# The stage behind the first attention, moved into the attention's units

## Chip, core and metric

The kernel runs on one core of one Trainium2 chip, as one launch. Each time is the device time of one whole run in microseconds (us), from the first instruction to the last. The engines are TensorE (PE in the rows, its weight loads PEld), VectorE (DVE), ScalarE (ACT), GpSimd (POOL) and SyncE (SP), which issues nearly all DMAs (SPq in the rows).

## What is computed

Input x has 8 sequences of 1024 tokens of 256 numbers, all float32. Cut to what matters:

```python
xn = layernorm(x)                                      # 8192 tokens x 256
# branch s: 16 heads of 16, causal, rotary on the input
q, k, v = rope(xn) @ Wq.T, rope(xn) @ Wk.T, xn @ Wv.T
s = softmax(causal(q @ k.T) / 4) @ v @ Wo.T + bo
# branch g: attention, then a mixture of experts
q, k, v = split(rmsnorm(xn, g1) @ w_qkv);  q, k = rope(q), rope(k)      # per head
z = xn + softmax(causal(q @ k.T) / 4) @ v @ w_o
h = rmsnorm(z, g2)
probs = softmax(h @ w_router)                          # 8 experts, top 2 each
# each expert keeps its 320 tokens of largest gate
z[tok] += gate * (relu(h[tok] @ w1[e]) @ w2[e])        # for each expert e
out = x + s * silu(z)
```

## The kernel before

Six stages follow one another, each in a block of its own, with a barrier between two of them. They hand data on through scratch arrays in HBM.

**project** (line 116) takes chunks of 512 tokens (16 chunks, each in four quarters of 128 tokens). It normalizes x, writes xn to HBM, and makes queries, keys and values of both attentions. Per quarter TensorE does: six 128x128 transposes (line 443: xn, its rotated form rx, and xr, which is xn times the root-mean-square factor), the queries and keys of branch g (line 455, two matmuls of 512 columns), the values of both branches (line 462, four of 256), the queries and keys of s (line 468) and transposes of rotated queries and keys (line 478). A float32 matmul appears as two records. The weights are loaded first (line 194). Queries and keys leave as three bfloat16 parts. A loop runs over five of the batches; the rest is written out.

**attend** (line 540) handles 64 units, a unit being one sequence and four heads of one branch. Units 0 to 31 are branch g, 32 to 63 branch s. A unit has nine steps of four heads. On TensorE a step holds four score tiles (line 670, three PSUM banks in rotation, each read by ScalarE's Exp, line 740), two groups of "maxima" matmuls (lines 629 and 647, for a later unit, reduced by VectorE, line 767), and in steps 1, 4, 6 and 8 the products with the values (line 687). The order is written out by hand. In step 6 a row of maxima goes through ScalarE (line 722) to SBUF, and SP writes it by three DMAs (line 598) into the query buffer of the next unit, whose first score waits for it. SP's order in a unit is: 13 loads for the unit three ahead (line 585: six bands of 16 partitions each for queries and keys, band 0 on partitions 0 to 15, band 1 on 16 to 31, and so on; line 587: values), the store of the unit's result (line 592), the three row DMAs. The result yo has, per head, 16 rows of sums and one row of the softmax denominator, not divided.

**block_mid** (line 901) is the stage behind the first attention. For each 128 tokens of branch g it transposes yo (849), takes reciprocals and multiplies (878, 881), transposes back (858), multiplies by w_o (867), adds xn to give z (1043), norms it (1050 to 1063), transposes h (1000) and makes router logits (1008). It writes z and h.

**route** picks tokens, **experts** gathers rows of h, computes, and adds into z. **finish** (line 1480) does the same transposes and division for branch s, multiplies by Wo, and computes the output, quarter by quarter, with two buffers for each load.

Of the kernel before, what the change touches and what calls it, by code (L numbers as in the profile page):

```python
# [48 lines left out]
def apart(engine, sem, value, passed):  # L49


    engine.wait_ge(sem, value)
    engine.sem_inc(passed, 1)


def looped(engine, count, body):


    body(0)
    with engine.Fori(1, count) as i:  # L60
        body(i)
# [8 lines left out]
def over_quarters(engine, step, first, loop_end, end):  # L70

    def turn(b):
        for half in range(2):
            def chunk(d, half=half):
                bb, hh = b + (half + d) // 2, (half + d) % 2
                return (bb, hh, 2 * bb + hh) if not isinstance(b, int) or 0 <= bb < B else None  # L80

            for q in range(4):
                step(chunk, q)

    for b in range(first, 1):
        turn(b)
    with engine.Fori(1, loop_end) as b:  # L87
        turn(b)
    for b in range(loop_end, end):
        turn(b)  # L90
# [22 lines left out]
NORM_STEPS = 4  # L113


def project(nc, x, w_main_t, w_qkv, g1, rope_main, rope_head, identity, xn_d, qk_d, v_d):
    with ExitStack() as ctx:
# [4 lines left out]
        w1 = sb("w1", [P, KC, 3 * E])  # L122
        w2 = sb("w2", [P, KC, 3 * E])
        g1c = sb("g1c", [P, KC])
        ident = sb("ident", [P, P])
# [4 lines left out]
        xr = [sb(f"xr{n}", [P, CT, E]) for n in range(2)]  # L130
# [10 lines left out]
        rrms = sb("rrms", [P, CT])  # L141
        neghalf = sb("neghalf", [P, CT])
        xt = [sb(f"xt{n}", [P, 3, KC, CH]) for n in range(2)]
# [22 lines left out]
        roped, rx_ready, xr_ready = sem("roped"), sem("rx_ready"), sem("xr_ready")  # L166
# [14 lines left out]
        def run(engine, step):  # L181
            over_quarters(engine, step, -1, B - 2, B + 1)

        with nc.Block() as block:

            @block.sync
            def _(sp):
                for dst, src in ((w1[:, :, :], w_main_t.rearrange("(k p) n -> p k n", p=P)),
                                 (w2[:, :, :], w_qkv.rearrange("(k p) n -> p k n", p=P)),
# [38 lines left out]
                run(sp, step)  # L228
# [7 lines left out]
            def _(pool):  # L236
# [8 lines left out]
                for n in range(2):  # L245
                    nc.gpsimd.memset(vst[n][:, :, :, :, HD + 1:VW], 0.0).then_inc(vconst, 1)
                    nc.gpsimd.memset(vst[n][:, :, :, :, HD:HD + 1], 1.0).then_inc(vconst, 1)
# [7 lines left out]
                def step(chunk, q):  # L255
# [13 lines left out]
                    if chunk(2):  # L269
# [5 lines left out]
                        elif q == 1:  # L275
                            at_least(pool, xr_ready, c)
                            pool.wait_ge(var_ready, 2 * c + 2)
                            nc.gpsimd.tensor_tensor(out=rrms[:, :], in0=ms[:, :], in1=neghalf[:, :],
# [4 lines left out]
                run(pool, step)  # L283

            @block.vector
            def _(dve):
                def scale_weights():
                    dve.wait_ge(w_in, 16 * 6)
# [3 lines left out]
                    dve.wait_ge(w_ready, KC)  # L292

                    nc.vector.tensor_scalar(w1[:, :, 0:E], w1[:, :, 0:E], 0.25, None, ALU.mult).then_inc(w_ready, 1)
                    nc.vector.tensor_scalar(w2[:, :, 0:E], w2[:, :, 0:E], 0.25, None, ALU.mult).then_inc(w_ready, 1)

                def norms(b, half, c, q):
# [28 lines left out]
                    elif q == 2:  # L326
                        if isinstance(c, int) and c == 0:
                            scale_weights()

# [9 lines left out]
                def rotate(half, c, t):  # L339
# [8 lines left out]
                    if t == 0:  # L348
                        at_least(dve, turned_done, CT * (c - 1))
                    dve.wait_ge(qk_done, s + 1)  # L350
                    nc.vector.tensor_tensor(ra_v, qk, cos, ALU.mult)
                    nc.vector.tensor_tensor(rb_v[:, :, 0::2], qk[:, :, 1::2], sin[:, :, 0::2], ALU.mult)
                    nc.vector.tensor_tensor(rb_v[:, :, 1::2], qk[:, :, 0::2], sin[:, :, 1::2],
                                            ALU.mult).then_inc(qk_read, 1)
# [21 lines left out]
                run(dve, step)  # L376

            @block.scalar
            def _(act):
                act.wait_ge(vconst, 4)  # L380
# [10 lines left out]
                def step(chunk, q):  # L391
                    if q == 3 and chunk(2):

                        _, half, c = chunk(2)
                        at_least(act, flipped, CT * (c - 1))
                        act.wait_ge(rsq, 2 * c + 2)
# [1280 lines left out]
```

## Time and profile before

| | us |
|---|---|
| median of three runs | 2981.94 |
| lowest, highest | 2981.54, 2985.2 |
| the profiled execution | 2978.94 |
| its span, first to last instruction | 2977.2 |
| busy: TensorE, VectorE | 2625.4 (88%), 2167.5 (73%) |
| busy: ScalarE, GpSimd | 1632.4 (55%), 737.7 (25%) |

The profile describes one execution. Busy time overlaps between engines, so it does not add up to the span. The time of a stage is the distance between the first DMA issues of two blocks, since each block begins by having SP load its constants. A row of the timeline has start, duration, engine, line, operation and tiles, and in brackets the engine's idle time before it and what ended it.

### The profile page before, as it was taken

What the parts mean: (1) busy time and instruction counts of PE and PEld (TensorE: products, weight loads), DVE (VectorE), ACT (ScalarE), POOL (GpSimd) and SP (SyncE); (2) the same over time, 40 slices, a digit from 0 to 9 for tenths busy, and PEclk for the clock granted to TensorE, in tenths of its full rate; (3) what the DMA queues carried; (4) which work ended last, traced back from release to release, by engine and by line L of the source; (5) the groups of instructions that cost most, each with busy time, mean ns of one, the idle gap of its engine ahead of it and who ended that gap; (6) DMA issues with size and microseconds to landing.
All of it is one profiled execution on the core that took longest, in us unless ns stands there. A gap on an engine that the chain in (4) does not pass through costs nothing. (4 is left out here: it accounts for less than half of the span.)

```text
span 2977.2 us, 50278 instructions
## 1 busy us (share of the span) xinstructions
PE 2625.4 (88%) x17882; PEld 1397.3 (47%) x17882; DVE 2167.5 (73%) x3458; ACT 1632.4 (55%) x3171; POOL 737.7 (25%) x912
## 2 busy tenths in 40 slices
PE   6999994899999999999999999999998892147967
PEld 4666661344444444444444444444443781135656
DVE  6988875677777777777777777777773676694156
ACT  3655551477777777777777777777776220000222
POOL 4555543121122112112112211211221110002623
PEclk9999995899999999999999999999999995556989
DMA  5888888565765665676566567556650881002588
GB/s 166 226 235 244 238 219 157 78 88 94 106 93 95 100 106 88 95 108 91 94 102 97 94 97 108 89 94 105 94 93 23 277 276 29 0 0 63 122 287 285
DMA packets 372129, 376.32 MB, mean 126 GB/s; under 512 B 44672, under 2 KB 292736, under 8 KB 371936
## 3 DMA queue, kind: packets, MB, share of 16 engines
q1 hardware_dynamic: 365552, 359.62, 58.9%
q0 software_dynamic: 6384, 14.11, 2.1%
q8 instruction: 123, 2.02, 0.3%
q14 instruction: 70, 0.57, 0.1%
HBM read 217.77 MB, written 154.27 MB: 125 GB/s over the span
## 5 line engine op out<-in xcount | busy, mean ns | idle before, releaser
L767 DVE TENSOR_REDUCE b_block_max<-b_sm 128x8 f32<-128x1024 f32 x1152 | 1332.8, 1216 | 391.3 <-PE b_sm L647 390.6
L740 ACT ACTIVATE b_probs<-b_st 128x512 f32<-128x512 f32 x2304 | 1222.0, 613 | 500.4 <-PE b_st L670 482.8
L670 PE MATMUL b_st<-b_qs,b_ks 99*128 99x512 bf16 (+3 forms) x3072 | 749.1, 327 | 18.9 <-DMA b_qs<-b_mrows 13.1
L629 PE MATMUL b_sm<-b_ks,b_qs 96*128 96x512 bf16 (+3 forms) x3072 | 713.7, 332 | 32.5 <-DMA b_ks<-qk_scratch 26.1
L798 POOL TENSOR_SCALAR_AFFINE_SELECT b_probs<-b_probs 128x1024 f32<-128x1024 f32 (+1 forms) x320 | 293.0, 916 | 1261.0 <-ACT b_probs L740 1261.0
L687 PE MATMUL b_acc<-b_probs,b_vv 128*32 128x512 f32 (+3 forms) x6144 | 548.6, 490 | 1.1 <-POOL b_probs L798 1.1
L629 PEld LDWEIGHTS b_sm<-b_ks,b_qs 96*128 96x128 bf16 x3072 | 265.1, 98 | 381.1 <-DVE b_block_max L767 135.3
L670 PEld LDWEIGHTS b_st<-b_qs,b_ks 99*128 99x128 bf16 x3072 | 267.9, 97 | 368.4 <-issue 185.3
L647 PE MATMUL b_sm<-b_mask,b_neg_ident 128*128 128x256 bf16 (+1 forms) x1280 | 327.1, 256 | 0.0
L687 PEld LDWEIGHTS b_acc<-b_probs,b_vv 128*32 128x32 f32 x6144 | 168.0, 109 | 242.1 <-issue 202.0
L647 PEld LDWEIGHTS b_sm<-b_mask,b_neg_ident 128*128 128x128 bf16 x1280 | 125.7, 98 | 53.0 <-issue 3.1
L1443 ACT ACTIVATE e_xet<-e_ps,e_g2c 128x320 f32<-128x320 f32 x16 | 7.6, 525 | 254.7 <-PE e_ps L1403 254.7
L468 PE MATMUL a_ps<-a_xt,a_w 128*128 128x512 f32 x256 | 122.0, 599 | 13.1 <-DVE a_main_rest L363 13.1
L455 PE MATMUL a_ps<-a_w,a_xt 128*128 128x512 f32 x256 | 122.5, 601 | 0.0
L462 PE MATMUL a_ps<-a_w,a_xt 128*128 128x256 f32 x512 | 121.6, 380 | 0.0
L462 PEld LDWEIGHTS a_ps<-a_w,a_xt 128*128 128x128 f32 x512 | 97.9, 191 | 41.3 <-issue 31.2
L1166 PE MATMUL d_ps<-d_hits,d_ones 128*128 128x24 f32 x30 | 9.3, 398 | 104.1 <-DVE d_hits L1245 104.1
L252 POOL TENSOR_TENSOR a_main_parts<-a_main_rest,a_main_parts 128x512 bf16<-128x512 f32 x64 | 74.4, 1162 | 79.6 <-ACT a_main_parts L389 79.6
L252 POOL TENSOR_TENSOR a_turned_parts<-a_turned_rest,a_turned_parts 128x512 bf16<-128x512 f32 x64 | 88.5, 1383 | 15.5 <-ACT a_turned_parts L389 15.5
L1373 POOL DMA_INDIRECT e_xe<-h_scratch,gather_row x24 | 23.2, 967 | 264.9 <-POOLq L1143 254.0
L892 ACT COPY c_out_ynt<-c_ps 128x256 f32<-128x256 f32 x64 | 23.8, 373 | 115.5 <-PE c_ps L858 115.5
L892 ACT COPY f_out_ynt<-f_ps 128x256 f32<-128x256 f32 x64 | 23.7, 372 | 113.2 <-PE f_ps L858 111.8
(184 smaller groups left out, 2737.4 us busy)
## 6 DMA issues: line engine op xcount, KB each, us to landing
b_qs<-qk_scratch SPq DMA_DIRECT2D x384, 128.0 KB, 6.7
b_ks<-qk_scratch SPq DMA_DIRECT2D x384, 128.0 KB, 7.2
v_scratch<-a_vst SPq DMA_DIRECT2D x128, 256.0 KB, 3.6
b_vv<-v_scratch SPq DMA_DIRECT2D x64, 512.0 KB, 11.0
y_scratch<-b_yo SPq DMA_DIRECT2D x64, 512.0 KB, 12.1
qk_scratch<-a_main_parts SPq DMA_DIRECT2D x128, 192.0 KB, 3.0
qk_scratch<-a_turned_parts SPq DMA_DIRECT2D x128, 192.0 KB, 3.3
c_out_yt<-y_scratch SPq DMA_DIRECT2D x16, 1024.0 KB, 7.1
```

The source lines that it names most:

```text
L252: nc.gpsimd.tensor_tensor(out=parts[q % 2][:, 2, :], in0=rest[q % 2][:, :], in1=parts[q % 2][:, 1, :], op=ALU.subtract).then_inc(lo, 1)
L455: last = nc.tensor.matmul(ps[:, 4, :], xt[half][:, 2, k, tok], w2[:, k, 0:2 * E], start=(k == 0), stop=(k == KC - 1))
L462: last = nc.tensor.matmul(ps[:, 5, a * E:(a + 1) * E], xt[half][:, src, k, tok], w[:, k, 2 * E:3 * E], start=(k == 0), stop=(k == KC - 1))
L468: last = nc.tensor.matmul(ps[:, 6, :], w1[:, k, q * P:(q + 1) * P], xt[half][:, 1, k, :], start=(k == 0), stop=(k == KC - 1))
L629: return nc.tensor.matmul(out[:, col:col + n], qs[r][0:SROWS, h, t * P:(t + 1) * P], ks[r][0:SROWS, h, first:first + n], start=start, stop ...
L647: last = nc.tensor.matmul(diagonal, neg_ident[:, :], mask[:, 0:diagonal.shape[1], :], start=False, stop=True, skip_group_check=True)
L670: last = nc.tensor.matmul(st[:, uses % BANKS, col:col + w], ks[r][0:MASK_TERM, h, j * P:(j + 1) * P], qs[r][0:MASK_TERM, h, 512 * (half + ...
L687: last = nc.tensor.matmul(acc[VW * h:VW * (h + 1), 512 - w:512], vv[u % RING][:, j, VW * h:VW * (h + 1)], probs[(STEPS * u + of) % PBUFS][ ...
L740: nc.scalar.activation(probs[n % PBUFS][:, h, :], st[:, uses % BANKS, :], ACT.Exp).then_inc(st_read, 1)
L767: nc.vector.tensor_reduce(to, of, AX.X, ALU.max).then_inc(sm_read, 1)
L798: nc.gpsimd.affine_select(out=at, in_=at, compare_op=ALU.is_ge, fill=0.0, base=0, pattern=pattern, channel_multiplier=-1).then_inc(mask_do ...
L892: self.nc.scalar.copy(self.ynt[t % 2][:, :, :], self.ps[:, 2 + t % 2, 0:KC * P].rearrange("p (k t) -> p k t", k=KC)).then_inc(self.ynt_rea ...
```

## The change

- `block_mid` and its helper `HeadsOut` are gone. Their work for 256 tokens (a "slot") is done in each of the attention units 7 to 38: two tiles of 128 tokens, in steps 2 and 5.
- The result of a unit is moved by SP from yo into `pair_y`, where two units (eight heads) share 128 partitions. The denominators go to HBM (`den_d`), come back as one 128x64 tile, are inverted by one VectorE instruction per pair of units, stored, and read back by eight DMAs that repeat each row over 16 partitions. GpSimd multiplies (four pieces a pair). The normalized result `yn_d` is stored; both branches use it.
- A tile on TensorE is now two matmuls with 264 columns: 256 of w_o and 8 of w_o times the router weights. It takes one more use of the three score banks. ScalarE copies it and squares it (with a sum), GpSimd adds xn and the part of the logits that comes from xn.
- `project` no longer makes xr. The root-mean-square factor is applied after the products (in VectorE's rotation, in ScalarE's copy of the values). Per quarter there are four transposes, two matmuls for the values with 512 columns, and two new ones with 8 columns for the logits of xn. It loads five more weights, and multiplies w_o by the router weights before the first chunk. Its loop is written out.
- z and its copy for the gather (`h_d`) are stored without the norm; `route` computes the norm factors of all tokens at once (one GpSimd power on 128x64) and multiplies logits and gates by them.
- The six bands of queries and keys lie on every sixth partition: band 0 on partitions 0, 6, 12, up to 90.
- `finish` loads the normalized result (512 KB a chunk in place of 1024), has no transposes, three buffers, and works on whole chunks.

On TensorE, one quarter of project in the middle of the stage (a_xn, a_rx, a_xr are the three forms of the tokens, a_xt their transposes, a_w and a_wv weights, a_wr router weights). Before:

```order
L443 MATMUL a_ps<-a_ident,a_xn 128x128 x2
L443 MATMUL a_ps<-a_ident,a_rx 128x128 x2
L443 MATMUL a_ps<-a_ident,a_xr 128x128 x2
L455 MATMUL a_ps<-a_w,a_xt 128x512 x2
L462 MATMUL a_ps<-a_w,a_xt 128x256 x4
L468 MATMUL a_ps<-a_xt,a_w 128x512 x2
L478 MATMUL a_ps<-a_ident,a_qkr 128x128 x4
```

After:

```order
L465 MATMUL a_ps<-a_ident,a_xn 128x128 x2
L465 MATMUL a_ps<-a_ident,a_rx 128x128 x2
L477 MATMUL a_ps<-a_w,a_xt 128x512 x2
L483 MATMUL a_ps<-a_wv,a_xt 128x512 x2
L491 MATMUL a_ps<-a_wr,a_xt 128x8 x2
L498 MATMUL a_ps<-a_xt,a_w 128x512 x2
L508 MATMUL a_ps<-a_ident,a_qkr 128x128 x4
```

Two transposes went, two matmuls of 8 columns came, and four of 256 columns became two of 512.

On TensorE, step 2 of an attention unit after the change (b_st are score banks, b_sm the maxima, b_yt the normalized result):

```order
L824 MATMUL b_st<-b_qs,b_ks 128x256 x2
L783 MATMUL b_sm<-b_ks,b_qs 128x512
L783 MATMUL b_sm<-b_ks,b_qs 128x384
L783 MATMUL b_sm<-b_ks,b_qs 128x128
L801 MATMUL b_sm<-b_mask,b_neg_ident 128x256
L824 MATMUL b_st<-b_qs,b_ks 128x256 x2
L854 MATMUL b_st<-wo_routed,b_yt 128x264 x2
L824 MATMUL b_st<-b_qs,b_ks 128x256 x2
```

The same place before:

```order
L670 MATMUL b_st<-b_qs,b_ks 128x256 x2
L629 MATMUL b_sm<-b_ks,b_qs 128x512
L629 MATMUL b_sm<-b_ks,b_qs 128x384
L629 MATMUL b_sm<-b_ks,b_qs 128x128
L647 MATMUL b_sm<-b_mask,b_neg_ident 128x256
L670 MATMUL b_st<-b_qs,b_ks 128x256 x4
```

The two matmuls of a tile stand between the second and the third head's scores; nothing else moved.

SP's queue from the loads of one unit to the row of maxima (b_qs, b_ks, b_vv are queries, keys, values). Before:

```order
L585 DMA b_qs<-qk_scratch 16x4x1024
L585 DMA b_ks<-qk_scratch 16x4x1024
L587 DMA b_vv<-v_scratch 128x8x128
L592 DMA y_scratch<-b_yo 128x1024
L598 DMA b_qs<-b_mrows 1x32x128 x3
```

After, in an odd unit that also has a slot, from the last of the moves to the first of the loads:

```order
L680 DMA b_pair_y<-b_yo 16x1024
L683 DMA den_scratch<-b_yo 1x1024
L702 DMA b_pair_den<-den_scratch 16x1024 x8
L668 DMA b_qs<-qk_scratch 16x4x1024
L668 DMA b_ks<-qk_scratch 16x4x1024
```

and from the last of the loads to the row of maxima:

```order
L668 DMA b_qs<-qk_scratch 16x4x1024
L668 DMA b_ks<-qk_scratch 16x4x1024
L670 DMA b_vv<-v_scratch 128x8x128
L720 DMA b_yt<-yn_scratch 128x2x256
L722 DMA b_xn<-xn_scratch 128x2x256
L734 DMA b_qs<-b_mrows 1x32x128 x3
```

The rows of lines 585 and 668 stand there six times each for queries and for keys, those of 680 and 683 four times. The three row DMAs had 13 loads and one store ahead of them; now they have 8 moves, 8 spreads, 13 loads and 2 loads of the slot. In an even unit the 8 spreads are missing, and one store and one small load are there instead.

The core of the diff, the new pieces of attend:

```diff
-                        at = slice(band * HD, (band + 1) * HD)
+                        at = slice(band, SROWS, BANDS)
...
+                def spread_inverse(p):
+                    sp.wait_ge(inverse_out, 16 * (p + 1))
+                    at_least(sp, normed, 4 * (p - 1))
+                    for g in range(2 * GH):
+                        sp.dma_start(pair_den[p % 2][HD * g:HD * (g + 1), :],
+                                     den_d[p, 1, g:g + 1, :].broadcast_to((HD, T))).then_inc(spread_in, 16)
...
+                for u in range(UNITS + 1):
+                    if u >= 4 and u % 2 == 0:
+                        store(u // 2 - 2)
+                    if u:
+                        move(u - 1)
+                        if u >= 3 and u % 2:
+                            spread_inverse(u // 2 - 1)
+                        if u + RING - 1 < UNITS:
+                            sp.wait_ge(pv_done, STEPS * u)
+                            load(u + RING - 1)
+                    if u >= 2 and u % 2 == 0:
+                        gather_dens(u // 2 - 1)
+                    if mid_slot(u + 1) is not None:
+                        load_mid(mid_slot(u + 1))
+                    if u + 1 < UNITS:
+                        rows(u + 1)
+                    if mid_slot(u) is not None:
+                        store_mid(mid_slot(u))
+                    if u >= 2 and u % 2 == 0:
+                        store_inverse(u // 2 - 1)
+                spread_inverse(PAIRS - 1)
+                store(PAIRS - 1)
...
+                def mid(slot, tile):
+                    uses = mid_uses(slot, tile)
+                    pe.wait_ge(st_read, uses - BANKS + 1)
+                    if tile == 0:
+                        pe.wait_ge(yt_in[slot % 2], 32 * (slot // 2 + 1))
+                    for k in range(KC):
+                        last = nc.tensor.matmul(st[:, uses % BANKS, 0:OW], yt[slot % 2][:, k, tile * P:(tile + 1) * P],
+                                                wo_routed[:, k, :], start=(k == 0), stop=(k == KC - 1))
+                    last.then_inc(st_ready, 1)
...
+                    nc.scalar.activation(junk[t % 2][:, :], z[slot % 2][:, tile, 0:E], ACT.Square,
+                                         accum_out=ssq[:, t:t + 1]).then_inc(ssq_ready, 1)
```

## Rows read from the trace of the kernel before

**Rows 1.** Timeline: ends and beginnings of stages (start us, us, engine, line, operation).
```profile
479.47 0.36 SPq L577 DMA_DIRECT2D b_ident_f<-in_identity  x1
...
2303.50 0.59 ACT L728 COPY b_yo<-b_acc 128x512 f32<-128x512 f32 x1 [2.36 <-PE b_acc L687]
...
2307.20 0.39 SPq L938 DMA_DIRECT2D c_wo<-in_w_o  x1
...
2473.89 0.35 SPq L1149 DMA_DIRECT2D d_ones<-in_ones  x1
...
2833.94 0.38 SPq L1508 DMA_DIRECT2D f_wo<-in_w_out_t  x1
```

**Rows 2.** Windows: stretch, busy us of PE, PEld, DVE, ACT, POOL, clock, DMA, GB/s.
```profile
100.00:200.00 100.00, 95.87 (x392) 60.94 (x391) 89.06 (x180) 60.39 (x110) 58.47 (x46) 1.00 0.88 234
...
1000.00:1400.00 400.00, 399.14 (x3089) 177.09 (x3088) 311.91 (x375) 290.60 (x569) 78.67 (x128) 1.00 0.64 97
...
2840.00:2900.00 60.00, 47.89 (x296) 41.34 (x297) 38.77 (x114) 19.52 (x38) 18.94 (x26) 0.95 0.93 320
```

**Rows 3.** Timeline of PE in project, one quarter (neighbouring records of two k merged).
```profile
204.11 0.38 PE L443 MATMUL a_ps<-a_ident,a_xn 128*128 128x128 f32 x2
...
204.76 1.88 PE L455 MATMUL a_ps<-a_w,a_xt 128*128 128x512 f32 x4
206.48 1.89 PE L462 MATMUL a_ps<-a_w,a_xt 128*128 128x256 f32 x8
208.21 1.96 PE L468 MATMUL a_ps<-a_xt,a_w 128*128 128x512 f32 x4
...
210.44 0.38 PE L443 MATMUL a_ps<-a_ident,a_xn 128*128 128x128 f32 x2
```

**Rows 4.** Timeline of PE in block_mid.
```profile
2402.29 1.03 PE L867 MATMUL c_ps<-c_wo,c_out_ynt 128*128 128x256 f32 x4
2403.16 0.60 PE L849 MATMUL c_ps<-c_ident,c_out_yt 128*128 128x128 f32 x4
...
2409.02 1.85 PE L1008 MATMUL c_ps<-c_wr,c_ht 128*128 128x8 f32 x16
2410.72 0.64 PE L849 MATMUL c_ps<-c_ident,c_out_yt 128*128 128x128 f32 x4
```

**Rows 5.** Timeline of PE in attend: first maxima, first score.
```profile
496.15 1.01 PE L629 MATMUL b_sm<-b_ks,b_qs 96*128 96x512 bf16 x2 [26.10 <-DMA b_ks<-qk_scratch]
...
545.12 0.59 PE L670 MATMUL b_st<-b_qs,b_ks 99*128 99x512 bf16 x1 [13.12 <-DMA b_qs<-b_mrows]
```

**Rows 6.** DMA view of 1200 to 1260, 40 slices of 1.5 us, and landing times.
```profile
GB/s 30 0 11 0 0 0 0 109 148 130 117 119 115 130 111 108 187 358 136 9 0 0 0 0 11 31 191 124 120 113 127 124 109 120 144 330 239 1 0 0
...
b_vv<-v_scratch SPq DMA_DIRECT2D x2, 512.0 KB, 11.0
```

**Rows 7.** Timeline of one unit: SP's first load and rows, PE's next unit.
```profile
1210.28 0.33 SPq L585 DMA_DIRECT2D b_qs<-qk_scratch  x1
1210.64 0.43 SPq L585 DMA_DIRECT2D b_ks<-qk_scratch  x1
1211.12 0.42 SPq L585 DMA_DIRECT2D b_qs<-qk_scratch  x1
...
1224.01 1.78 SPq L598 DMA_DIRECT2D b_qs<-b_mrows  x3
...
1232.31 0.60 PE L670 MATMUL b_st<-b_qs,b_ks 99*128 99x128 bf16 x3
```

**Rows 8.** The row DMAs of line 598, all of the run.
```profile
DMA to landing us min/median/max: 1.8/3.9/15.6
```

**Rows 9.** Waits from 560 to 2260: who waited, in total, times, longest.
```profile
PEld b_sm L629 <- DVE b_block_max L767: 120.0, 434, 0.4
```

**Rows 10.** Groups of instructions by line: busy us, mean ns, idle before.
```profile
L1548 POOL TENSOR_TENSOR f_res<-f_s,f_x 128x256 f32<-128x256 f32 x64 | 46.7, 730 | 99.3 <-DVE f_s L1588 99.3
L278 POOL TENSOR_TENSOR a_rrms<-a_ms,a_neghalf 128x4 f32<-128x4 f32 x16 | 17.0, 1061 | 57.5 <-DVE a_ms L324 57.5
L784 POOL TENSOR_TENSOR b_rest<-b_top,b_mparts 128x32 f32<-128x32 f32 x64 | 15.8, 247 | 5.4
```

## What I expected, before the changed kernel ran

> **What bounds the kernel now.** I first read where the stages begin and end [rows 1]: project and attend up to 2307.2, block_mid to 2473.9, route and experts to 2833.9, finish to 2977.2. So the stage that goes is 166.7 us and finish 143.3. Then I read the windows [rows 2]. In attend TensorE is busy 399.1 of 400 us at full clock, VectorE 78% and ScalarE 73%: TensorE sets the pace, and each matmul put in there costs its own time unless it fills a wait. In project TensorE is busy 95.9 of 100, VectorE 89, and the DMA engines 88%: TensorE again, with two others close behind. In finish the DMA engines are busy 93% and move 320 GB/s: that stage is bound by bytes.
>
> The sum is made against the profiled span of 2977.2 us. That execution took 2978.94 us (1.74 more), and the median of the three runs is 3.0 above it. I carry both over unchanged.
>
> **1. The stage behind the first attention goes: -166.7.** Nothing else ran beside it; a barrier stood on either side.
>
> **2. Project: +18.** One quarter takes 210.44 - 204.11 = 6.33 us, back to back on TensorE [rows 3]. The xr transposes are a third of 204.76 - 204.11 = 0.65 us, so -0.22. The values take 208.21 - 206.48 = 1.73 us as eight records of 256 columns, and four records of 512 at the pace of line 455 (1.72 us) cost the same. The 8-column matmuls: sixteen records took 1.70 us in block_mid [rows 4], 0.106 each, four a quarter: +0.43. Net +0.21 x 64 quarters = +14. Some 4 of 100 us TensorE idles there, so I take +12. At the start, five more loads issue at about 0.5 us each, and the product of w_o with the router weights passes TensorE, VectorE, TensorE, VectorE ahead of the first rotation: 2.5 + 3.5, +6. Bounds: +5 (all of it in gaps) to +30 (VectorE, at 89%, slowed by the new scalar operand).
>
> **3. The beginning of attend: -20.** The first maxima start 16.7 us after the first load of the block, waiting for the bands, and 13.1 us are later lost waiting for the first row DMAs, which queue behind four units of loads [rows 5]. While bands of queries and keys arrive, the DMA view shows 108 to 130 GB/s; in the slices where the 128-partition transfers run, 358 [rows 6]. Twelve bands of 128 KB at 118 GB/s are 13.3 us. My reading is that sixteen neighbouring partitions share few ways into SBUF, and every sixth partition spreads over nearly all. Then the bands come as fast as SP issues them, one per 0.47 us [rows 7], 5.7 us a unit. First maxima 7 us earlier, and the 13.1 us go. Bounds: 0 (no gain) and -26.
>
> The Trainium skill's page "SBUF — State Buffer", section "Door 1: The DMA port swizzle", has a table of 16 ports of eight partitions; by it 16 neighbouring partitions reach 4 ports, about 109 GB/s, and partitions 0, 6 to 90 reach 13. The trace's 108 to 130 fits the first half of this; no run has shown the second half yet. The same page says that two transfers in flight do not add up their ports, and the changed kernel adds moves and spreads over 16 neighbouring partitions; by that rule they stay slow.
>
> **4. The body of attend: +44.** 64 tiles, two matmuls each, four records. Line 867 shows 0.87 us for four records of 256 columns [rows 4], so 0.90 for 264: +57 if nothing absorbs it. But TensorE's weight loads wait for VectorE's reductions 120 us in all, 434 times [rows 9], 1.9 us a unit, mainly in the steps without values, and steps 2 and 5 are such steps. A tile put there gives VectorE time to catch up. I let 0.6 us a unit be absorbed, and give 0.2 back because ScalarE's two copies and two squares come just where TensorE waits for a score bank: (1.8 - 0.6 + 0.2) x 32 = 44. Bounds: 20 (most of the waits absorbed) and 90 (nothing absorbed, and 1 us a unit lost to ScalarE). GpSimd's new work (0.73 us for 128x256, [rows 10]; four a pair and two a unit) is hidden: it is busy 79 of 400 us. VectorE's reciprocal waits for a DMA that has some 4 us to spare. GpSimd and VectorE gate nothing there.
>
> What is queued behind the new DMAs matters more. In rows 7 SP begins a unit's loads at 1210.3, the row DMAs go at 1224.0 (+13.7), and the next unit's first score is at about 1232.5 (+22.2), inside the last row of the group. In an odd unit with a slot the row DMAs now stand behind 31 DMAs that begin about 1 us later: 1 + 31 x 0.47 = 15.6. The row of maxima is ready at about 13.7 + 1.2, so they go at 15.6, are issued by 17.4 and land 1.8 to 3.9 us later [rows 8], at 19.2 to 21.3, against a due time of 22.2 + 1.2 = 23.4. Two to four us are left. So I price this at 0; the cover is those two to four us.
>
> **5. The end of attend: +21.** Today the block ends 3.7 us after the last yo copy [rows 1]. Afterwards that copy is followed by a chain: eight moves (3.8 + 1.8 to land), gather 2.3, reciprocal 0.6, store 2.3, eight spreads (3.8 + 1.8), four GpSimd pieces (2.9), store of 512 KB 3.5, about 25 us in all. Bounds +12 to +30.
>
> **6. Route: +6.** A GpSimd power on 128x4 takes 1.06 us, while a subtraction on 128x32 takes 0.25 [rows 10]. Not shown is a power on 128x64. It is between 1.1 us (all of it fixed cost) and 64/4 x 0.8 = 13. Some 3.6 us of it hide behind the load of constants. I take 8, so 4.4, and 1 to 2 for the extra multiplications. Bounds 0 to +13.
>
> **7. Finish: -19.** A chunk moved 2.62 MB (1024 KB of yo, three times 512 KB), now 2.10 MB. At 320 GB/s that is 8.2 and 6.6 us. I take 6.8, since more of the bytes come in short rows: 109 us for 16 chunks, 15 for start and last chunk: 124 against 143.3. TensorE needs 16 records of 0.22, 3.5 us a chunk at full clock and 7 at half, so it is not the bound at full clock. Bounds -32 to -3.
>
> Sum: -166.7 + 18 - 20 + 44 + 21 + 6 - 19 = -116.7. Span 2860.5, that execution 2862.2, and the median **about 2865 us**, 3.9% less.
>
> **Rivals.**
>
> *The row DMAs come late in odd units.* If the new DMAs take SP 0.6 us each, as the row DMAs themselves do (1.78 for three, [rows 7]), the 31 take 18.6, and the rows land at 23.2 to 25.3 against 23.4: about 1 us of TensorE idle in 31 odd units, +31: 2896. For it: many more DMAs. Against it: the band loads go at 0.47.
>
> *More is absorbed.* The tiles cost 0.65 us a unit, since VectorE's waits are 1.9 a unit, and finish holds 320 GB/s: 2865 - 23 - 12 = about 2830.
>
> *The stride gives nothing, slower than before.* If the bands stay at 118 GB/s, a unit's bands take 13.3 us. In odd units they begin at +8.5, values and slot add 3, so the row DMAs, behind them in the queues, land at 8.5 + 16.3 + 1.8 = 26.6, or 28.7 with the median landing, against 23.4: 3.2 to 5.3 us in 31 odd units, and 0 to 1.6 in 31 even ones, with the 20 of term 3 lost: +120 to +234, 2985 to 3099, say 3040. It begins to cost below about 155 GB/s. For it: I have seen no strided transfer. Against it: the same queue shows 358 GB/s when all partitions are written, so the engines and HBM can do it.
>
> By the skill's table of ports the stride more than triples the ways into SBUF; by its rule on two transfers the rates of moves and spreads do not add to it. The first lowers this rival's chance, the second leaves it where it is.
>
> **How the numbers follow.** Forecast 68%, with its own range 2843 to 2890; late rows 14%; more absorbed 13%; stride useless 4%, and 1% for some other stall of the same size. The range for 8 in 10 goes from 2828 to 2912: it takes in the first two rivals and the bounds of terms 2, 4 and 7 in one direction at a time. About 0.2%, 6 us, is what a measurement of this kernel can tell from no change. Faster by more than that 0.94, within it 0.01, slower 0.05.
>
> **What would show it.** Project's quarter at 6.5 us. First maxima about 9 us into attend and no wait for the first row DMAs. While bands arrive, over 200 GB/s. Units of 28.7 to 29.3 us for slots, 27.5 without; TensorE's first score of odd units without a wait on b_mrows. Some 25 us between the last yo copy and the first load of route. A power of 3 to 13 us on GpSimd. Finish of 120 to 128 us with DMA over 90% busy. The prediction is wrong if odd units are longer than even ones (term 4's cover gone), if waits on a DMA show up inside attend, or if project grows by more than 30 us.

## The result, and the profile after

| | before | after |
|---|---|---|
| median | 2981.74 us | 2928.36 us (2922.06 to 2932.17) |
| profiled execution: time, span | 2978.94, 2977.2 us | 2932.17, 2930.4 us |
| ratio of the medians | | 0.9819, 95% interval 0.9801 to 0.9838 |

The kernel is faster by 53 us. The forecast was 117, and its range (2828 to 2912) doesn't hold the result. I first took the borders of the stages again, as in [rows 1] (timeline: start us, us, engine, line, operation).

```profile
486.55 0.35 SPq L660 DMA_DIRECT2D b_ident_f<-in_identity  x1
...
2431.36 0.58 ACT L895 COPY b_yo<-b_acc 128x512 f32<-128x512 f32 x1 [2.36 <-PE b_acc L841]
...
2452.39 0.36 SPq L1112 DMA_DIRECT2D d_ones<-in_ones  x1
...
2823.63 0.38 SPq L1483 DMA_DIRECT2D f_wo<-in_w_out_t  x1
```

They give a table by term. The border between the beginning and the body of attend is the first copy of yo (559.83 us before, 552.04 after), and that between body and end is the last.

| term | forecast | measured | how it is worked out |
|---|---|---|---|
| 1 block_mid | -166.7 | -166.7 | gone |
| 2 project | +18 | +7.1 | 486.55 - 479.47 |
| 3 beginning of attend | -20 | -14.9 | 65.5 against 80.4 from first load to first yo copy |
| 4 body of attend | +44 | **+135.7** | 1879.3 against 1743.7 |
| 5 end of attend | +21 | +17.3 | 21.0 against 3.7 |
| 6 route | +6 | +11.5 | 255.7 against 244.2, up to the first load of experts |
| 7 finish | -19 | **-36.5** | 106.8 against 143.3 |
| sum | -116.7 | -46.8 | with -0.3 in experts |

Two terms lie outside their bounds, and the body of attend alone (92 us over its forecast) explains more than the whole miss: finish and project together came out 28 us better than forecast and hide a part of it. The windows that answer to [rows 2] (stretch, busy us of PE, PEld, DVE, ACT, POOL, clock, DMA share, GB/s):

```profile
100.00:200.00 100.00, 99.76 (x370) 54.73 (x369) 89.71 (x185) 52.40 (x111) 57.31 (x47) 1.00 0.86 237
1000.00:1400.00 400.00, 389.15 (x2947) 185.22 (x2948) 292.33 (x352) 289.34 (x605) 114.48 (x200) 1.00 0.48 140
2840.00:2900.00 60.00, 41.97 (x161) 32.83 (x159) 26.09 (x21) 10.57 (x10) 25.18 (x11) 0.91 1.01 345
```

In attend TensorE, busy 399.1 of 400 us before, has 10.9 us of gaps in 400. The view of waits from 540 to 2432 (who waited for whom: us in total, times, longest) names them:

```profile
PE b_st L824 <- DMA b_qs<-b_mrows: 34.4, 29, 2.0
PE b_sm L783 <- DVE b_block_max L954: 31.0, 30, 2.3
DVE b_inverse L967 <- DMA b_dens<-den_scratch: 18.8, 17, 1.8
```

The first is the recorded rival of the late rows, down to its size (+31 forecast). The other two belong together. In the timelines of DVE and PE in an even unit without a slot VectorE waits 1.75 us for the gathered denominators, with its maxima queued behind the reciprocal, and TensorE then waits 2.23 us for a free bank:

```profile
2164.20 0.55 DVE L967 RECIPROCAL b_inverse<-b_dens 128x64 f32<-128x64 f32 x1 [1.75 <-DMA b_dens<-den_scratch]
```
```profile
2165.89 0.47 PE L783 MATMUL b_sm<-b_ks,b_qs 96*128 96x512 bf16 x1 [2.23 <-DVE b_block_max L954]
```

I had priced this at nothing. It is a cost of even units without a slot: they take 28.5 to 31.5 us, while nearly all even units with a slot take 29.60, as they also do in e3 below, where no gather is late. Both waits are for transfers that SyncE issues late, and its timeline of an odd unit with a slot, against [rows 7], shows why:

```profile
1349.42 0.53 SPq L680 DMA_DIRECT2D b_pair_y<-b_yo  x1
1349.99 0.44 SPq L683 DMA_DIRECT2D den_scratch<-b_yo  x1
1350.47 0.53 SPq L680 DMA_DIRECT2D b_pair_y<-b_yo  x1
...
1353.63 4.73 SPq L702 DMA_DIRECT2D b_pair_den<-den_scratch  x8
1358.40 0.61 SPq L668 DMA_DIRECT2D b_qs<-qk_scratch  x1
1359.06 0.59 SPq L668 DMA_DIRECT2D b_ks<-qk_scratch  x1
1359.70 0.59 SPq L668 DMA_DIRECT2D b_qs<-qk_scratch  x1
...
1366.08 0.59 SPq L670 DMA_DIRECT2D b_vv<-v_scratch  x1
...
1367.93 1.84 SPq L734 DMA_DIRECT2D b_qs<-b_mrows  x3
```

A load of a band, 0.43 us on 16 neighbouring partitions [rows 7], takes 0.59 and goes every 0.64 on every sixth. The eight spreads, 4.73 us here, take 3.5 to 5.1 in other units. From the first move to the row DMAs 18.5 us pass, for the 15.6 less 1 that I had worked out (31 times 0.47). The rival's condition, 31 DMAs in 18.6 us, is met almost exactly. It had 14%.

The row itself was ready long before. ScalarE's copy of it to SBUF (timeline of ACT) ends 4.5 us before SyncE comes to the row DMAs at 1367.93. In the kernel before they followed at once (copy at 1223.72, row DMAs at 1224.01 [rows 7]). After:

```profile
1363.18 0.27 ACT L888 CAST b_mrows<-b_st 96x128 bf16<-96x128 f32 x1
```

The waits add up to 65 us, and one more cost goes with them. After the wait of 2.23 us the granted clock falls to the lower of its two levels (1.2 GHz) for a while (windows of PE and the rest, as above):

```profile
2164.00:2166.00 2.00, 0.11 (x1) 0.12 (x2) 1.80 (x3) 0.56 (x2) 0.64 (x1) 1.00 0.08 16
2166.00:2168.00 2.00, 2.00 (x10) 0.71 (x12) 1.92 (x2) 0.54 (x1) 0.00 (x0) 0.51 0.00 0
2168.00:2170.00 2.00, 2.00 (x16) 0.40 (x8) 0.26 (x1) 0.06 (x1) 0.00 (x0) 0.63 0.03 8
2170.00:2172.00 2.00, 2.00 (x17) 1.02 (x13) 0.84 (x1) 1.22 (x3) 0.00 (x0) 1.00 0.00 0
```

That is 2 x 0.49 + 2 x 0.37 = 1.7 us of lost clock. Between 552 and 2360 there are eight such places, each at the end of a wait of 1.6 to 2.3 us or just behind it (at 677, 735, 954, 1759, 1992, 2166, 2258 and 2285): an estimate of 13.6 us in all. Not every such wait has one: those of 1.98 us at 651 and 2.07 at 1818 don't. In the kernel before, the granted clock is 1.00 from 560 to 2280, without an exception.

### The profile page after: what moved, and what is told of

Read it like the earlier page. It is cut to its first block and busy times, and to the rows that moved or that the text cites. A ratio compares the mean times of both kernels' runs of the same rounds, so it can differ in the third digit from the quotient of the medians.

```text
span 2930.4 us, 46219 instructions
## 1 busy us (share of the span) xinstructions
PE 2524.0 (86%) x16614; PEld 1254.2 (43%) x16614; DVE 2034.8 (69%) x2858; ACT 1595.8 (54%) x3219; POOL 858.6 (29%) x1102
## 5 line engine op out<-in xcount | busy, mean ns | idle before, releaser
L923 ACT ACTIVATE b_probs<-b_st 128x512 f32<-128x512 f32 x2304 | 1244.2, 607 | 559.8 <-PE b_st L824 535.5
L824 PE MATMUL b_st<-b_qs,b_ks 99*128 99x512 bf16 (+3 forms) x3072 | 760.1, 328 | 40.2 <-DMA b_qs<-b_mrows 34.4
L841 PE MATMUL b_acc<-b_probs,b_vv 128*32 128x512 f32 (+3 forms) x6144 | 557.5, 496 | 1.1 <-POOL b_probs L1018 1.1
L783 PEld LDWEIGHTS b_sm<-b_ks,b_qs 96*128 96x128 bf16 x3072 | 275.6, 98 | 403.5 <-DVE b_block_max L954 140.5
L483 PE MATMUL a_ps<-a_wv,a_xt 128*128 128x512 f32 x256 | 120.4, 593 | 0.0
L998 POOL TENSOR_TENSOR b_pair_y<-b_pair_y,b_pair_den 128x256 f32<-128x256 f32 x128 | 89.1, 726 | 104.2 <-DMA b_pair_den<-den_scratch 104.2
L1516 PE MATMUL f_ps<-f_wo,f_yn 128*128 128x256 f32 x256 | 68.8, 432 | 41.8 <-DMA f_yn<-yn_scratch 41.7
L398 ACT CAST a_main_parts<-a_ps 128x512 bf16<-128x512 f32 x64 | 37.7, 590 | 91.4 <-DMA qk_scratch<-a_main_parts 50.2
L247 POOL TENSOR_TENSOR a_turned_parts<-a_turned_rest,a_turned_parts 128x512 bf16<-128x512 f32 x64 | 82.6, 1290 | 13.8 <-ACT a_turned_parts L402 13.8
```

The costliest lines, as they stand in the source:

```text
L247: nc.gpsimd.tensor_tensor(out=parts[q % 2][:, 2, :], in0=rest[q % 2][:, :], in1=parts[q % 2][:, 1, :], op=ALU.subtract).then_inc(lo, 1)
L483: last = nc.tensor.matmul(ps[:, 5, :], xt[half][:, 0, k, tok], wv[:, k, :], start=(k == 0), stop=(k == KC - 1))
L783: return nc.tensor.matmul(out[:, col:col + n], qs[r][0:SROWS, h, t * P:(t + 1) * P], ks[r][0:SROWS, h, first:first + n], start=start, stop ...
L824: last = nc.tensor.matmul(st[:, uses % BANKS, col:col + w], ks[r][0:MASK_TERM, h, j * P:(j + 1) * P], qs[r][0:MASK_TERM, h, 512 * (half + ...
L841: last = nc.tensor.matmul(acc[VW * h:VW * (h + 1), 512 - w:512], vv[u % RING][:, j, VW * h:VW * (h + 1)], probs[(STEPS * u + of) % PBUFS][ ...
L923: nc.scalar.activation(probs[n % PBUFS][:, h, :], st[:, uses % BANKS, :], ACT.Exp).then_inc(st_read, 1)
```

## The experiments

Each ran in three rounds beside the kernel before. Numbers are medians, and where I give a unit's length it is the distance between the copies of the second half of yo on ScalarE.

### e1: the reciprocal two steps later

```diff
-INVERT_STEP = 6
+INVERT_STEP = 8
```

> INVERT_STEP 8 instead of 6: VectorE's reciprocal stands two steps (some 6 us) later in its queue; nothing else changes. Theory 1 (the two waits are separate, each a cost of SyncE's queue; after its trace TensorE loses 33.2 us behind VectorE's reciprocal waiting for the gather, and 34.4 us for the row DMAs): the 33 us go, the 34 stay: 2928 - 33 = 2895, TensorE's wait on b_block_max under 3 us. Theory 2 (a shared limit: VectorE or the transfers themselves; a wait taken away comes back at the row DMAs of the next unit, because these then are late by more): no gain, 2920 to 2930, and the waits on b_mrows grow from 34 to some 60 us.

Measured: 2897.85 us, 30 less than the changed kernel. The waits in attend:

```profile
PE b_st L824 <- DMA b_qs<-b_mrows: 30.4, 29, 1.8
PE b_sm L783 <- DVE b_block_max L954: 11.5, 30, 0.4
```

The late gather is off the path and nothing came back at the rows: theory 1. The places with a low clock go from eight to three, which with the waits makes up the 30 us. But 11.5 us stay, where theory 1 had under 3. They are 0.38 for each of 30 reciprocals, though the data are there now. What is left to wait for is the reciprocal itself, 0.55 us ahead of VectorE's maxima. Even units without a slot take 27.91 us, before 27.50. I had left the reciprocal out of the sum.

### e2 and e3: fewer loads ahead of the rows

The loads for a later unit are split: four of the six bands stay where they were, and the last two bands of queries and keys and the values go behind the row DMAs. In e2 this is done in odd units alone, in e3 in all. The edit of e3, cut:

```diff
                         if u + RING - 1 < UNITS:
                             sp.wait_ge(pv_done, STEPS * u)
-                            load(u + RING - 1)
+                            load(u + RING - 1, range(4), False)
...
                     if u + 1 < UNITS:
                         rows(u + 1)
+                    if u and u + RING - 1 < UNITS:
+                        load(u + RING - 1, range(4, BANDS))
```

> In odd units the last two bands of queries and keys and the values (5 of 13 loads, some 3.2 us of SyncE) are issued behind the row DMAs; even units as in the changed kernel. Theory 1 (the rows are late because SyncE issues them late; the longest wait is 2.0 us): the 34.4 us on b_mrows go, the reciprocal's 33 us stay: 2928 - 34 = 2894. Theory 2 (the rows are issued in time and land late behind 16-partition moves and spreads): rows still land late, at least half of the wait stays: 2911 or more. A third possibility, the maxima of VectorE and the row's split are late by themselves: nothing changes, 2928.

> The same split of the loads in every unit, so that in even units the gather of the denominators too stands 3.2 us earlier in SyncE's queue; the reciprocal stays at step 6. Theory 1: both waits go (the reciprocal waited at most 1.8 us): 2928 - 34 - 33 = 2861, and TensorE is busy over 99% of attend. Theory 2: 2900 or more, waits on DMA stay inside attend.

Measured: e2 2896.22 us, e3 **2861.98** us (ratio to before 0.9584, interval 0.9565 to 0.9603). The expectations were 2894 and 2861. In e2's waits none is left on the row DMAs, in e3's neither these nor a steady one on the denominators. What is left of TensorE behind VectorE in e3:

```profile
PE b_sm L786 <- DVE b_block_max L957: 11.5, 30, 0.4
```

Five DMAs, 3.2 us of SyncE's time, moved behind three others are worth 66 us: 54 of waits (34.4 on the rows and 19.5 on the gather), and the eight places with a low clock, of which e3 has none before 2323.

The move does two things at once, and the runs don't tell them apart. The rows are issued sooner: in a unit of e3 0.9 us after ScalarE's copy (1338.17 to 1339.10), for 4.5. And they land sooner after that, which fits the five loads no longer being under way ahead of them. The landing times of the row DMAs in the changed kernel and in e3 (min, median, max):

```profile
DMA to landing us min/median/max: 1.8/3.7/4.8
```
```profile
DMA to landing us min/median/max: 1.8/1.9/4.1
```

For the gather the median goes from 4.1 to 2.2. So theory 1 holds for its time, but late issue is only a part of its cause.

With the waits gone, e3's units can be read one by one: 27.50 and 27.91 us without a slot, 29.19 and 29.60 with one. So a slot costs **1.69 us, 0.845 a tile**, and a reciprocal 0.41. Body of e3: 1812.9 us, 69.3 more than before: 32 x 1.69 = 54, 31 x 0.41 = 13, and 2 in the last two units, where the granted clock falls twice (2323 and 2344).

### e4: the bands back on neighbouring partitions

```diff
-                        at = slice(band, SROWS, BANDS)
+                        at = slice(HD * band, HD * (band + 1))
```

> The changed kernel with the bands of queries and keys on 16 neighbouring partitions, as before. SyncE's issue of a band should go back from 0.64 to 0.47 us, 2 us a unit. Theory 1 (issue is what counts): late rows and late gathers shrink by 2 us each and all but vanish (-60), the beginning of attend loses some 15 us: about 2885, so that the stride costs more than it gives. Theory 2, the recorded rival on transfers (bands at 118 GB/s take 13.3 us a unit and everything behind them in the queues is late by 3 to 5 us in each odd unit): 3000 or more, waits on b_mrows over 100 us.

Measured: 3308.97 us, 380 more. Theory 1 is refuted in this form, and the forecast rival was right in kind and too small in size. SyncE does issue a band every 0.47 us again, but the page's landing times of bands and values go from 2.7 and 4.7 us back to 6.7 and 11.4:

```profile
b_qs<-qk_scratch SPq DMA_DIRECT2D x384, 128.0 KB, 6.7
b_ks<-qk_scratch SPq DMA_DIRECT2D x384, 128.0 KB, 7.0
...
b_vv<-v_scratch SPq DMA_DIRECT2D x64, 512.0 KB, 11.4
```

and TensorE waits in every unit for something that stands behind them, in one unit the rows and in the next the gather (view of waits, 540 to 2500):

```profile
PE b_st L824 <- DMA b_qs<-b_mrows: 163.4, 28, 11.1
PE b_sm L783 <- DVE b_block_max L954: 126.7, 26, 7.0
```

From the second on, units take 34.2 to 37.8 us, all but the last three. The row DMAs now land 9.0 us after their issue (median), for 3.7. A part of the 380 us is again clock: 0.93 granted between 1000 and 1400, for 1.00. The longer issue of a strided DMA is therefore a small price: with slow bands the new moves, gathers and rows, all behind them, would make the kernel 11% slower than before.

### f1: the stride alone, in the kernel before

```diff
-                        at = slice(band * HD, (band + 1) * HD)
+                        at = slice(band, SROWS, BANDS)
```

> The kernel before with one line changed: bands on every sixth partition. Theory 1 (the stride gives attend's beginning and nothing else; SyncE's longer issue, 0.64 for 0.47 us, ends a unit's loads 2.2 us later, at +8.3, well ahead of the row DMAs at +13.7): first maxima at some 10 us instead of 16.7 and no wait of 13.1 for the first rows: -20, 2963. Theory 2 (in the steady units too the kernel before pays for slow bands, without a stall that the trace shows): below 2950. Theory 3 (the longer issue costs in each unit): 2980 or more.

Measured: 2965.56 us, ratio 0.9935 (0.9918 to 0.9951), 19.3 less. Theory 1: the full units stay at 27.51 us (before 27.50). The first maxima, in the timeline of PE:

```profile
490.35 1.01 PE L629 MATMUL b_sm<-b_ks,b_qs 96*128 96x512 bf16 x2 [20.39 <-DMA b_ks<-qk_scratch]
```

They come 11.0 us after the block's first load at 479.37, for 16.7 [rows 5], and the wait of 13.1 us for the first rows is gone. So the same line is worth 19 us in one kernel and 380 in the other: what it is worth depends on how much stands behind the bands in the queue.

### f2: half of each tile left out

On e3. The product over the second half of the inner dimension is missing, so the projection is incomplete.

```diff
-                    for k in range(KC):
+                    for k in range(1):
                         last = nc.tensor.matmul(st[:, uses % BANKS, 0:OW], yt[slot % 2][:, k, tile * P:(tile + 1) * P],
-                                                wo_routed[:, k, :], start=(k == 0), stop=(k == KC - 1))
+                                                wo_routed[:, k, :], start=True, stop=True)
```

> Run e3 with half of each tile's product left out (two of its four records; the output of the projection is therefore incomplete). Everything around a tile, its bank, ScalarE's copy and square, GpSimd's additions, stays. Theory 1 (each column put into attend costs TensorE its own time, nothing is absorbed): 64 x 2 x 0.22 = -28, 2834; a unit with a slot shrinks from 29.19 to 28.3. Theory 2 (the tile's price is that of its bank and of the waits for ScalarE around it, and the columns themselves lie in VectorE's slack, as the prediction assumed in part): less than -10, above 2852.

Measured: 2843.06 us, 19 less than e3: between the two. A slot costs 1.14 us instead of 1.69, so two records are worth 0.275 us a tile, not 0.44. The full tile at 0.845 is within 0.04 of its four records at 0.22 (0.88), with next to nothing absorbed. With half of it gone, the scores behind a tile meet a bank that ScalarE hasn't read yet, a wait that e3 doesn't have (view of waits of f2, 1000 to 1400, with 28 tiles):

```profile
PEld b_st L827 <- ACT b_probs L926: 10.9, 28, 0.6
PE b_st L827 <- ACT b_probs L926: 2.4, 14, 0.2
```

So a shorter tile gives back only 0.6 of its time, while a full one costs nearly all of it.

### f3: the zeros first

```diff
+                nc.gpsimd.memset(zeros[:, :, :], 0.0).then_inc(const_ready, 1)
+                pool.wait_ge(const_ready, 3)
                 for n in range(RING):
                     nc.gpsimd.memset(ks[n][SROWS:MASK_TERM, :, :], 1.0).then_inc(ones_ready, 1)
                 pool.wait_ge(ones_ready, RING)
-                nc.gpsimd.memset(zeros[:, :, :], 0.0).then_inc(const_ready, 1)
-                pool.wait_ge(const_ready, 3)
```

> Run e3 with GpSimd's memset of the zeros, on which TensorE's first matmul waits through const_ready, ahead of the four memsets of 3.5 us each. Theory 1: the first maxima now wait for the bands alone (12 x 0.64 + 2.7 = 10.4 us after the block's first load, for 14.9): -4.5, 2857.5. Theory 2 (the first scores wait for something later anyway, the rows of unit 0 or GpSimd's memsets of ones): no change, 2862.

In the changed kernel the first maxima wait for GpSimd, 14.9 us into the block (timeline of PE):

```profile
501.49 1.04 PE L783 MATMUL b_sm<-b_ks,b_qs 96*128 96x512 bf16 x2 [23.73 <-POOL b_zeros L1024]
```

In f3 they wait for the bands:

```profile
498.23 1.01 PE L786 MATMUL b_sm<-b_ks,b_qs 96*128 96x512 bf16 x2 [19.70 <-DMA b_ks<-qk_scratch]
```

That is 10.9 us after its first load at 487.32, 4.0 sooner. The median, 2858.80, is 3.2 under e3's, and the two spreads touch (2856.66 to 2861.67 against 2859.24 to 2862.93), so it is the trace rather than the time that shows this. Project took 1.2 us longer in f3's profiled execution than in e3's.

### f4: the power inside attend, the last moves on two queues

On f3. VectorE makes the mean squares in unit 40, and GpSimd the power in four pieces:

```diff
+RRMS_UNITS = (42, 44, 46, 48)
...
+                        if s == 5 and u in RRMS_UNITS:
+                            pool.wait_ge(rsq, 1)
+                            pool.wait_ge(ms_ready, 1)
+                            n = TILES // 4
+                            at = slice(n * RRMS_UNITS.index(u), n * (RRMS_UNITS.index(u) + 1))
+                            nc.gpsimd.tensor_tensor(out=rrms[:, at], in0=ms[:, at], in1=neghalf[:, :],
+                                                    op=ALU.pow).then_inc(rsq, 1)
```

> All that the runs so far suggest, on top of the zeros first: the power of -0.5 (10.6 us on GpSimd at the start of route) is taken in four pieces in units 42 to 48 of attend, where the squares are complete and GpSimd is free for some 10 us a unit; and at the end of attend the last four moves and four of the eight last spreads go through ScalarE's queue. Expected: -4.5 for the zeros, -10.5 for the power, -3 for the tail: 2844. If the power's pieces hold up a diagonal (GpSimd behind TensorE's values), up to 10 us come back: 2854.

Measured: 2846.47 us, 12.3 less than f3. In the changed kernel's route the power takes 10.57 us (timeline of POOL), of which 3.4 pass while VectorE waits for constants anyway and 7.2 are a wait of its own (timeline of DVE):

```profile
2452.77 10.57 POOL L1124 TENSOR_TENSOR d_rrms<-d_ms,d_neghalf 128x64 f32<-128x64 f32 x1 [0.23 <-DVE d_ms L1173]
```
```profile
2455.99 0.23 DVE L1175 CAST d_iota<-d_iota_f 128x128 bf16<-128x128 f32 x1 [3.37 <-DMA d_slots<-in_slot_rows]
2463.37 0.69 DVE L1178 TENSOR_TENSOR logits<-logits,d_rrms 128x512 f32<-128x512 f32 x1 [7.16 <-POOL d_rrms L1124]
```

In f4 a piece takes 2.92 us on GpSimd, and the units that hold them are as long as the others (27.91):

```profile
1763.08 2.92 POOL L1066 TENSOR_TENSOR rrms<-b_ms,b_neghalf 128x16 f32<-128x16 f32 x1
```

Route takes 248.3 us for 255.7 in f3, so the power was worth 7.4 and not the 10.5 expected. The end of attend is 3 us shorter: from the last yo copy at 2358.52 to route's first load at 2376.89 it takes 18.4 us, for 21.3 in f3. Another 2.7 us lie in project, whose code is the same in both (attend's first load at 484.65 for 487.32). So the two changes themselves gave 10.4 for 13.5, and that the total came near its forecast is luck.

### g1 and g2: two and four buffers in finish

g1 is e3 with two buffers, g2 is f4 with four.

```diff
-    BUFS = 3
+    BUFS = 2
```

> Run e3 with two buffers in finish for each of yn, z, x and the result instead of three; as many bytes. In the changed kernel's trace finish moves 364 GB/s between 2860 and 2900, before at most 323 with two buffers. Theory 1 (the third buffer keeps loads under way while a chunk waits for its store, and that is what the prediction left out when it kept 320 GB/s): the 33.5 MB at 323 GB/s take 104 us, plus what is not covered at start and end, some 15: finish 117 to 122 instead of 106: 2862 + 13 = 2875. Theory 2 (the rate rose because short rows of yo, 2 KB of 128 partitions in four tiles, and the transposes are gone, whatever the buffers): no change, 2862.

> Run f4 with four buffers in finish instead of three. If depth still limits: 2 to 4 us less, 2843; if the DMA engines are full at three (share 1.05 in the middle of finish): no change, 2846.5.

Measured: g1 2898.82 us, 37 more than e3, and g2 **2842.04** us (ratio 0.9524, 0.9494 to 0.9553), 4.4 less than f4. The ratios of g2 and f4 (0.9536) don't differ clearly, since the kernel before ran 3.9 us faster beside g2 than beside f4; the stage in the trace does. Finish takes 145.0 us in g1 (2753.6 to 2898.6), 105.3 in e3, 105.4 in f4 and 99.4 in g2. The windows in the middle of finish, of g1, e3 and g2 in turn:

```profile
2800.00:2850.00 50.00, 26.84 (x93) 20.88 (x92) 14.70 (x12) 6.34 (x6) 14.06 (x6) 0.80 0.76 243
```
```profile
2790.00:2830.00 40.00, 29.42 (x114) 23.05 (x113) 17.15 (x14) 7.40 (x7) 16.22 (x8) 0.91 1.05 362
```
```profile
2760.00:2820.00 60.00, 42.73 (x179) 33.91 (x178) 28.00 (x23) 11.75 (x12) 27.29 (x12) 0.97 1.07 381
```

With two buffers the stage moves a fifth fewer bytes than before and is no faster than before (143.3). With whole chunks the number of buffers decides, and by three times what I expected of it. Before, quarter-chunk steps kept two buffers going at 320 GB/s [rows 2]. Now whole chunks pass from engine to engine. That a buffer is therefore held longer, so that a third one is needed, is my reading and not shown: the step from quarters to whole chunks was not itself undone.

## Why the prediction was wrong, point by point

**1, block_mid.** Right to the tenth, as it has to be when a stage is removed between two barriers.

**2, project.** The quarter is right: 6.47 us (201.21 to 207.68) against 6.5 forecast and 6.33 before, with four records of 8 columns at 0.36 us together:

```profile
201.21 0.38 PE L465 MATMUL a_ps<-a_ident,a_xn 128*128 128x128 f32 x2
...
205.08 0.51 PE L491 MATMUL a_ps<-a_wr,a_xt 128*128 128x8 f32 x4
205.44 1.96 PE L498 MATMUL a_ps<-a_xt,a_w 128*128 128x512 f32 x4
...
207.68 0.38 PE L465 MATMUL a_ps<-a_ident,a_xn 128*128 128x128 f32 x2
```

TensorE is now busy 99.8 of 100 us, for 95.9, so its gaps took in more than the 2 of 14 us that I allowed. I didn't test this term, and where the +6 for its start went stays open. Project also varies from execution to execution: in the runs that share its code attend's first load comes between 484.4 and 487.3.

**3, beginning of attend.** The mechanism is right (f1: -19.3 for -20) and so, nearly, is the rate of "over 200": while bands arrive, the slices show 178 to 224 GB/s (DMA view of 1340 to 1400, 40 slices of 1.5 us), for 108 to 130 before [rows 6]. The mean can't be more than 205, since SyncE issues 128 KB only every 0.64 us; the 316 to 354 behind them are the values and the larger loads:

```profile
GB/s 11 0 0 0 0 0 0 82 57 90 161 74 87 142 224 197 223 178 194 316 352 354 274 11 11 0 0 52 90 49 145 208 197 231 197 162 333 298 191 208
```

Of the 5 us that are missing 4 are the zeros, which now hold const_ready behind four memsets (f3: 4.0). I had listed that wait nowhere. It also explains the first maxima at 14.9 us for the 9 that were forecast; without it they come at 10.9.

By the Trainium skill's page "SBUF — State Buffer", section "Door 1: The DMA port swizzle", every sixth partition should reach 13 ports for 4. No run here shows the ports. What the runs show agrees with it: the stride alone takes the landing time of a band from 6.7 to 2.7 us in f1 as in the changed kernel.

**4, body of attend: the step that failed.** Four parts were mis-sized or left out.
- "Two to four us are left", the cover of the row DMAs. It rested on 0.47 us for each of the 31 DMAs, and I had taken this from loads on neighbouring partitions in the same breath in which I changed their stride. Measured, from one to the next: 0.64 for loads, 0.53 for moves, 0.44 to 0.64 for spreads; the 13 loads alone take 2.2 us more than forecast. The cover was negative: 34.4 us of waits, gone in e2. The sign that the prediction named for this came too: odd units with a slot take some 30.4 us, even ones 29.6.
- "VectorE's reciprocal waits for a DMA that has some 4 us to spare." The same wrong price, 13 loads between the moves and the gather. Late by up to 1.8 us: of 31 us some 19 (e1: 31.0 to 11.5). The rest is the reciprocal's own time, some 0.4 us, 30 times.
- "I let 0.6 us a unit be absorbed." Next to nothing was: a slot costs 1.69 (e3), and eight records at 0.22 are 1.76. I had read 120 us of PEld waiting in [rows 9] as slack of TensorE, while [rows 2] had it busy 399.1 of 400. Here a weight load that waits does so under a running matmul, and frees no time. The 57 us at 0.90 a tile, which I worked out first and then reduced, are within 3 of the 54 measured.
- The clock was in no term. Behind waits of 1.6 to 2.3 us it fell eight times to its lower level, an estimate of 13.6 us.

Together 54 for the tiles, 34.4 for the rows, 31.0 behind VectorE, 13.6 for the clock and 2 in the last units are 135.0 of the 135.7.

**5, end of attend.** +17.3 for +21. The items of the chain as listed add up to 22.8 us, not to the 25 that the sum uses; measured are 21.0.

**6, route.** The power takes 10.57 us, not 8, in its bounds of 1.1 to 13. Of it 3.4 us hide behind the constants, as forecast (3.6), and 7.2 are left for 4.4. The other 4.3 of the 11.5 stand against 1 to 2 for multiplications; the first of these takes 0.7, and the rest I didn't trace.

**7, finish.** Bytes as forecast, the rate not: 345 GB/s between 2840 and 2900 for 320. I took the rate as a limit of the DMA engines, since they were 93% busy, and passed over the third buffer that the diff adds. g1 shows that without this buffer the stage would have gained nothing (145.0 for 143.3), g2 that a fourth gives 6 us more.

**The rivals.** Late rows happened, at the price given (34 for 31). Its 0.6 us for each DMA is right as a mean alone, made of 0.53, 0.59 and 0.64 in the unit shown, so the closeness is in part luck. It explains half of the 66 us. Its 14% was too little for a condition that hung on one duration that no row showed. "More is absorbed" was wrong on the tiles, of which next to nothing was absorbed, and right on finish, which came out even faster than it said. "The stride gives nothing" was the right alarm: e4 is what would have followed, 3309 us for 3099 at its worst.

## What to carry to other kernels

Count every DMA ahead of an urgent one on its queue, at a price measured in such a queue and with the bytes that it puts ahead, and when the cover comes out at a few microseconds, issue the urgent one first: here that one move was worth 66 us, more than the change itself had brought. Take slack only from the engine's own idle time, never from waits of a helper that runs under it. And a DMA share above 90% doesn't say that the rate is final: look at how many chunks are under way.

## What was not expected of the hardware

- SyncE needs longer to issue the same 128 KB to every sixth partition: 0.59 against 0.43 us, 0.64 against 0.47 from one to the next, in both kernels (f1 has 0.59 to 0.60 too). It isn't the shape of the DMA itself alone: the load of the values behind the bands, whose shape never changed, goes from 0.43 to 0.59 too, and is back at 0.43 in e4. The view of b_vv in the kernel before and in f1 (ns, min/median/max):

```profile
L587 SPq DMA_DIRECT2D b_vv<-v_scratch x64: 423/428/1842, 486.0 to 2205.8; - x64
```
```profile
L587 SPq DMA_DIRECT2D b_vv<-v_scratch x64: 578/588/1978, 488.0 to 2189.5; - x64
```

- The rate of finish goes from 243 over 362 to 381 GB/s with two, three and four buffers, and the mean share of the DMA engines in the records then passes 1 (1.05, 1.07).
- GpSimd's power grows with its columns: 1.06 us for 4 [rows 10], 2.92 for 16, 10.57 for 64, some 0.16 us a column.
- After a wait of 2.2 us TensorE's matmuls were slower for a while: at 2165.89 a record of the maxima takes 0.47 us and a later one 0.63, where 0.39 is usual, and the granted clock between 2166 and 2168 is 0.51 instead of 1.00. So a stall of 1.6 to 2.3 us can cost 1.7 more than its own length, and did so eight times here.
